# Four buffers for the adjacency sums, and each row shift in the turn of its own measure

### Which function is being tuned?

```python
h = relu(layernorm(x))                       # first stage: measure, shift, rectify
Wh = einsum('nf,hfd->hnd', h, W)             # 8 heads of 64
e_src, e_dst = Wh . a1, Wh . a2
att = softmax(where(adj > 0, leaky_relu(e_src + e_dst.T), -9e15))
enc = elu(att @ Wh)                          # heads side by side
x = x + relu(relu(relu(enc @ W1.T + b1) @ W2.T + b2) @ W3.T + b3) @ W4.T + b4   # dense stage
...
adj2 = (adj + adj.T) * 0.5 + eye             # third layer: the sum adj + adj.T is made in the dense stage
```

### Which lines change?

In `project` the first chunk of x is loaded ahead of the weights, the first measure comes ahead of placing the attention heads, and each tile's shift moves from the turn after its measure, where it stood behind the next measure, to the end of the turn of its own measure. In `dense` the sums get four buffers, each with its semaphore, in place of two; one of them is the scratch tile, so the ACT step that loads its table writes to another tile.

```diff
             with nc.allow_non_contiguous_dma(reason="attention columns"):
                 ...
+            load_x(0)
             sp.dma_start(w_sb, weight.rearrange("(k p) n -> p k n", p=P)).then_inc(w_in, 16)
-            for c in range(4):
+            for c in range(1, 4):
                 load_x(c)
...
+            measure(0)
             place_heads()
-            measure(0)
+            shift(0)
             measure(1)
-            shift(0)
+            shift(1)
             for t in range(2, NT + 4):
                 if t < NT:
                     measure(t)
-                if t - 1 < NT:
-                    shift(t - 1)
                 if t - 2 < NT:
                     keep_turned(t - 2)
...
                 if t >= 4:
                     keep_d(t - 4)
+                if t < NT:
+                    shift(t)
...
-    adj_in, mean = m.f32(168, 3, N), m.f16(192, 2, N)
+    adj_in, mean = m.f32(168, 3, N), [m.f16(192, N), m.f16(196, N), m.f16(98, N), m.scratch[:, :].bitcast(F16)]
...
                     sp.wait_ge(added, t + 1)
-                    sp.dma_start(mean_rows[tile_rows(t), :], mean[:, t % 2, :]).then_inc(mean_stored[t % 2], 16)
+                    sp.dma_start(mean_rows[tile_rows(t), :], mean[t % 4]).then_inc(mean_stored[t % 4], 16)
...
-            act.activation(m.scratch[:, 0:1], m.minus_half[:, :], ACT.Copy)
+            act.activation(y2[:, 0:1], m.minus_half[:, :], ACT.Copy)
...
-                    wait(dve, mean_stored[t % 2], 16 * (t // 2))
-                    dve.scalar_tensor_tensor(mean[:, t % 2, :], adj_in[:, t % 3, :], 1.0, m.adj_t[:, t, :], ALU.mult, ALU.add,
+                    wait(dve, mean_stored[t % 4], 16 * (t // 4))
+                    dve.scalar_tensor_tensor(mean[t % 4], adj_in[:, t % 3, :], 1.0, m.adj_t[:, t, :], ALU.mult, ALU.add,
```

More of the change, by code:

```diff
@@ L691, in dense @@
         beta_in, shifted, added = sem("beta_in"), sem("shifted"), sem("added")
-        adj_landed, mean_stored = [sem(f"adj_landed{k}") for k in range(3)], [sem(f"mean_stored{k}") for k in range(2)]
+        adj_landed, mean_stored = [sem(f"adj_landed{k}") for k in range(3)], [sem(f"mean_stored{k}") for k in range(4)]
         block = ctx.enter_context(nc.Block())
@@ L720, in _ @@
                 sp.wait_ge(stored[lane], NT // 4 * 16)
-            for lane in range(2):
-                sp.wait_ge(mean_stored[lane], NT // 2 * 16)
+            for lane in range(4):
+                sp.wait_ge(mean_stored[lane], NT // 4 * 16)
         @block.gpsimd
```

### What does the profiler show before the change?

The page is one execution under the profiler, slowest core; times in us unless marked ns, Lnnn a source line. Parts: engine busy times, 40 slices in busy tenths (PEclk is TensorE's granted clock), DMA queues, the critical chain, the costliest instruction groups (busy, mean ns, idle before and its releaser), DMA issues. The chain is left out here.

```text
span 2322.5 us, 29904 instructions
## 1 busy us (share of the span) xinstructions
PE 1969.0 (85%) x9067; PEld 873.7 (38%) x9067; DVE 1470.3 (63%) x4333; ACT 1121.6 (48%) x1299; POOL 341.8 (15%) x526
## 2 busy tenths in 40 slices
PE   5799999997555799999997388888888949999999
PEld 3432222222223344444443144443443424444444
DVE  3228999994456767766661698888888847122311
ACT  2467777772114233333333888888888625211100
POOL 1001111110631011111111001001010036000210
PEclk6699999998877899999998699999999979999999
DMA  4340101003661000000002300000000046020001
GB/s 181 138 149 0 37 0 37 1 0 106 267 229 49 13 30 26 31 31 31 31 29 105 109 11 21 21 11 21 10 21 19 10 159 221 0 95 0 0 32 41
DMA packets 59746, 135.03 MB, mean 58 GB/s; under 512 B 7720, under 2 KB 14760, under 8 KB 55528
## 3 DMA queue, kind: packets, MB, share of 16 engines
q1 hardware_dynamic: 59088, 131.64, 16.1%
q10 hardware_dynamic: 544, 2.16, 0.3%
HBM read 94.92 MB, written 38.86 MB: 58 GB/s over the span
## 5 line engine op out<-in xcount | busy, mean ns | idle before, releaser
L601 DVE SCALAR_TENSOR_TENSOR arena<-arena,scratch 128x1024 f32<-128x1024 f32 x256 | 312.9, 1285 | 69.1 <-ACT arena L578 69.1
L578 ACT ACTIVATE arena<-arena,scratch 128x1024 f32<-128x1024 f32 x256 | 273.0, 1138 | 84.1 <-PE banks L650 84.1
L644 PE MATMUL banks<-arena,scratch 128*64 128x512 f32 x1024 | 240.1, 608 | 19.4 <-DVE arena L601 12.6
L1354 PE MATMUL banks<-arena 128*128 128x512 f16 x768 | 177.2, 385 | 22.2 <-DVE arena L1177 22.2
L1768 PE MATMUL banks<-arena 128*128 128x512 f16 x768 | 175.0, 379 | 5.9 <-DVE arena L1545 5.8
L1688 ACT ACTIVATE scratch<-arena 128x2048 int8<-128x2048 f32 x80 | 159.9, 1999 | 32.5 <-DVE arena L1562 30.1
L1694 ACT ACTIVATE scratch<-arena 128x2048 int8<-128x2048 f32 x80 | 159.9, 1998 | 1.6
L644 PEld LDWEIGHTS banks<-arena,scratch 128*64 128x64 f32 x1024 | 68.7, 138 | 188.2 <-issue 127.5
L1805 PE MATMUL banks<-arena 128*128 128x512 f16 x512 | 114.9, 383 | 10.2 <-ACT arena L1714 10.2
L650 PE MATMUL banks<-arena,ones 128*32 128x512 f32 x1024 | 123.1, 598 | 0.0
L1354 PEld LDWEIGHTS banks<-arena 128*128 128x128 f16 x768 | 74.8, 99 | 115.1 <-DVE arena L1177 24.8
(11 more groups left out here) (324 smaller groups left out, 3307.1 us busy)
## 6 DMA issues: line engine op xcount, KB each, us to landing
arena<-in_adj_t SPq DMA_DIRECT2D x16, 1024.0 KB, 4.8
arena<-in_adj SPq DMA_DIRECT2D x16, 1024.0 KB, 8.7
mean_rows<-arena SPq DMA_DIRECT2D x16, 512.0 KB, 5.6
x_rows<-arena SPq DMA_DIRECT2D x32, 256.0 KB, 3.3
y_rows<-arena SPq DMA_DIRECT2D x32, 256.0 KB, 2.0
arena<-y_rows SPq DMA_DIRECT2D x32, 256.0 KB, 3.0
arena<-mean_rows SPq DMA_DIRECT2D x16, 512.0 KB, 5.8
arena<-u_rows SPq DMA_DIRECT2D x3, 2048.0 KB, 9.2
```

What stands on the lines that cost most here:

```text
L578: act.activation(weights[:, slot * 4 + q, :], u_all[r % 2][:, q, :], ACT.Exp, bias=bias).then_inc(exp_done, 1)
L601: dve.scalar_tensor_tensor(w, w, d_at(m.dst_floor, t, quad * 4 + q), m.adj_t[:, t, half * HALF:(half + 1) * HALF], ALU.max, ALU.mult).then ...
L644: pe.matmul(ps_sum[pair][64 * q:64 * q + 64, c * BANK:(c + 1) * BANK], own[:, slot, (2 * pair + q) * HD:(2 * pair + q + 1) * HD], weights[ ...
L1354: last = pe.matmul(ps_x, at[:, g % 2, a, j * P:(j + 1) * P], xf[:, 4 * g + j, b, :], start=first and a == b, stop=final and a == 1)
```

### How long did it take before?

| what | us |
|---|---|
| median of 3 runs | 2329.88 (2327.01 to 2331.13) |
| the profiled execution | 2324.35, span 2322.5 |
| PE busy | 1969.0 (85% of the span) |
| DVE busy | 1470.3 (63%) |
| ACT busy | 1121.6 (48%) |
| POOL busy | 341.8 (15%) |
| first stage up to the feature matmuls | 0 to 96.35 |
| dense stage, first matmul to the next stage's first DVE step | 559.59 to 682.33 |

### What happened to the run time?

The edit saved 1.6% of the run time.

The changed kernel takes 2291.38 us (median of 4 runs, 2287.91 to 2296.93) against 2328.45 us before (2326.49 to 2331.13): a ratio of 0.9842, 95% interval 0.9819 to 0.9865, or 37 us less. The forecast was 2313 us in a range of 2299 to 2320.

A forecast was written before the change was run, and what follows sets the result against it. In both changed stages the order of the queues, not an engine's speed, was taken to set the end. First stage 11 + dense stage 5 = 16 us off 2329.9; predicted 2313 us, range 2299 to 2320.

The forecast's parts named there:

- The serial turn and its 0.8 us: First stage, tiles 2 to 15: measure leaves the serial loop, about 0.8 us less a turn, some 9.8 us over twelve turns.
- The clock held at its level of before: First loop: TensorE's granted clock is 0.52; the sum of 16 us includes nothing for a rise.
- a rise, worth up to 15 us more: First loop: busier turns might lift TensorE's clock to 1.0, halving its 3 us a turn; chance 0.25.
- forecast 1.5: First stage's opening: x ahead of the weights and one shift earlier may give 1.5 us.
- Nothing behind the loop takes it back: Feature matmuls, TensorE busy 53.8 of 54.0 us, simply start earlier; the first stage's gain of about 11 us is kept.
- The dense stage, 5 us: Dense stage: four buffers turn store waits into load waits; 1.5 to 2 us in groups one, three, four, little in two.
- The way to the slower side: Slower GpSimd bias additions and crowded queue cost the dense stage 10 us, later clock rise 5 us: 2334 us; slower 0.03.

### Why the forecast had the direction and not the size

**The main cause.** The kernel became 37 us faster because the first loop's turns (from the rectification of one tile to that of the next) fell from 5.12 to 2.99 us. Of these 2.13 us only 0.8 are the measure that left the serial chain; 1.3 us are TensorE's clock, which ran at half rate in the old loop (granted 0.52, the same groups of matmuls 1.11 + 1.89 us long) and at full rate in the new (granted 1.00, 0.66 + 1.05 us). The runs fill a table of order against clock, us per turn:

| | half clock | full clock |
|---|---|---|
| shift behind the next measure (old) | 5.12 (before) | 3.79 (old order, idle time filled with unused transposes) |
| shift ahead of the next measure (new) | 4.33 (new order, first four turns after a pause) | 2.99 (after) |

Down a column the order is worth 0.8 us; along a row the clock is worth 1.3. TensorE waited 1.98 us per turn for the rectified tile in the old loop and waits 1.2 us in the new one. Filling the old loop's wait with transposes that nobody reads brought the full clock and a kernel of 2307.91 us against 2325.36, with no other change; so it is TensorE's idleness in the turn that loses the clock, and the order works mostly by removing idleness. The length of the wait and its share of the turn changed together in these runs, so they do not tell which of the two counts. The new order alone, with the old opening and two buffers, took 2298.64 us against the same 2325.36, and the new opening alone, with x loaded ahead of the weights, 2321.56.

The Trainium skill, in "TensorE: Matmul & The Clock Gate", section "Part 1: The HAM clock gate (the "warmup" mystery)", says that the throttled rate is the default and that activity releases it, between 1.2 and 2.4 GHz. The traces agree: the same twelve matmuls take 1.11 + 1.89 us at a granted 0.50 and 0.66 + 1.05 us at 1.00, and more work in TensorE's wait moved the old loop from the one to the other.

**The serial turn and its 0.8 us: right.** The forecast read the turn as one chain through four engines and the measure as 0.8 us of it. Both columns of the table confirm it. Its count is a little high: twelve turns at 5.12 - 4.33 = 0.79 us are 9.5 us and not 9.8, and eleven of the twelve had a measure; and 2329.9 - 16 is nearer 2314 than the 2313 that was written.

**The clock held at its level of before: this step failed.** The forecast's sum took the granted 0.52 as a property of the loop and put the clock at nothing; a rise, worth up to 15 us more, stood beside the sum with a chance of 0.25. It happened, and it was worth 15 to 16 us: the price was right, the level in the sum wrong. In the first stage 26.6 us went, against 11 forecast: 2.2 up to the rectification of tile 3 (at 29.90 before, 27.71 after; forecast 1.5), 22.5 in the 12 turns from there to the last (58.38 before, 35.88 after), 1.9 from there to the feature matmuls (8.07 and 6.16). Eleven turns with a measure at 0.8 us are 9 us of this, and the part ahead of tile 3 is 2; the remaining 15 to 16 us are the clock. Had the sum taken the clock as full it would have been 2313 - 15 = 2298 us. That lies just outside the range too, at its lower end: the range had no room for the rise that the forecast itself had priced.

The trace before held a hint. Its loop kept the full clock for about two turns (3.80 and 4.09 us long) and then lost it:

```profile
29.90 0.81 ACT L376 ACTIVATE arena<-arena,norm 128x512 f32<-128x512 f32 x1 [4.23 <-DVE norm L307]
30.77 0.66 PE L416 MATMUL banks<-eye,arena 128*128 128x128 f32 x4 [2.09 <-ACT arena L376]
...
33.70 0.81 ACT L376 ACTIVATE arena<-arena,norm 128x512 f32<-128x512 f32 x1 [2.99 <-DVE norm L307]
...
37.79 0.81 ACT L376 ACTIVATE arena<-arena,norm 128x512 f32<-128x512 f32 x1 [3.27 <-DVE norm L307]
...
38.66 1.11 PE L416 MATMUL banks<-eye,arena 128*128 128x128 f32 x4 [1.98 <-ACT arena L376]
```

So its level was not settled by the work alone, and a change of 0.8 us in TensorE's wait could well decide it.

**Nothing behind the loop takes it back: right.** The forecast let the feature matmuls simply start earlier. From the start of the first to that of the last it takes 55.2 us before and 55.3 after: the earlier start is kept.

**The dense stage, 5 us: right in sum.** The forecast had the waits for stores turn into waits for the last load of each group of four sums, landing some 2 us earlier. With the four buffers alone the kernel took 2319.08 us, a ratio of 0.9979 (0.9967 to 0.9992), and the stage is 4.0 us shorter in the full change. As foreseen the wait moved from the store to the fourth load of each group: 43.8 us of waits for stores before, 40.6 us of waits for these loads after, because the sync queue issues that load behind the group's output stores (the load of the second group's last tile goes out 62.8 us into the stage after and 63.0 us before). Counted from the stage's first matmul, the four groups of sums end 2.2, 1.6, 3.1 and 3.9 us earlier. By group that is a gain of 2.2, a loss of 0.6, and gains of 1.5 and 0.8 us: the forecast of 1.5 to 2 us in the first, third and fourth held for two of them.

**The way to the slower side: did not happen.** The forecast feared slower bias additions on GpSimd and a later rise of the clock in the feature matmuls. The sixteen bias additions took 27.80 us before and 27.81 after, and the feature matmuls ran at full clock as before (their first sixteen took 7.13 us in both).

**What stays open.** About 6 us of the 36.5 between the two profiled executions lie in stages that the change does not touch. For the 3.2 us behind the dense stage the scatter between runs covers it. The 2.8 us lie in the attention stage, which took 460.5 us from the first feature matmul to its end in the profile after, and 462.9 to 464.0 in the six others. Two short stretches of it make the difference: in both the same matmuls, after the same wait, run faster, as they do at a higher clock; before and then after:

```profile
346.06 5.35 PE L644 MATMUL banks<-arena,scratch 128*64 128x512 f32 x16 [2.15 <-ACT arena L584]
...
551.35 3.58 PE L662 MATMUL banks<-arena,scratch 128*128 128x512 f32 x4 [1.41 <-DVE arena L619]
```

```profile
318.32 3.65 PE L646 MATMUL banks<-arena,scratch 128*64 128x512 f32 x16 [2.15 <-ACT arena L586]
...
523.61 1.96 PE L664 MATMUL banks<-arena,scratch 128*128 128x512 f32 x4 [1.41 <-DVE arena L621]
```

The sixteen take 5.35 us in all six other profiles, the four 3.45 to 3.75. Whether the change brings this about or the one profiled execution, the fastest of its kernel's four, had it by chance is not shown.

### What carries over to other kernels?

In a loop that hands one tile through several engines in turn, look at TensorE's granted clock and at how long it idles per turn: where the clock is at half, a step taken out of the chain can pay twice, by its own length and by the clock. A forecast should then price the turn at both levels, and give its range room for both, instead of copying the level of before into the sum. A cheap test is to fill TensorE's wait with matmuls that nobody reads: here it made the old loop 17 us faster and priced the clock by itself. More buffers help only up to the next thing in the same queue: here the waits for stores became waits for loads, and the stage won 4 us of 123.

### What did the runs show of the hardware?

The granted-clock column can be wrong for a whole loop. With the four dense buffers alone the first loop's windows row (granted clock third from the end) reads 1.00, while its transposes and products last as long as at half clock:

```profile
36.00:92.00 56.00, 34.98 (x156) 21.71 (x156) 19.30 (x65) 18.30 (x21) 7.39 (x20) 1.00 0.21 76
```

```profile
46.21 1.12 PE L416 MATMUL banks<-eye,arena 128*128 128x128 f32 x4 [1.98 <-ACT arena L376]
47.26 1.89 PE L423 MATMUL banks<-arena 128*16 128x128 f32 x8
```

The mean over an execution is no safer: of sixteen executions of the kernel before, seven give a mean granted clock of 0.948 to 0.950 and nine 0.931 to 0.938, with median times of 2326.1 and 2325.2 us. The length of a known group of matmuls (1.11 or 0.66 us here) is the safer reading. The Trainium skill warns of this in "TensorE: Matmul & The Clock Gate", section "Seeing it yourself": it calls the clock events of a trace unreliable at times. This trace agrees.

The old loop has no fixed level of the clock. In the profile before it fell to half at about 36 us and stayed there up to the last tile; with the opening alone it ran one turn at full clock and fell again; with the four dense buffers alone it came back after eleven turns of the same kind at half clock, without any change in TensorE's wait:

```profile
82.15 1.11 PE L416 MATMUL banks<-eye,arena 128*128 128x128 f32 x4 [1.98 <-ACT arena L376]
...
87.28 0.66 PE L416 MATMUL banks<-eye,arena 128*128 128x128 f32 x4 [1.98 <-ACT arena L376]
```

The new order held the full clock from tile 3 to the end of the loop in both traces without a pause, and, brought to half clock by a pause of 18.77 us, was back at full after four turns. The waits of TensorE in the two orders are 1.98 and 1.18 us a turn at half clock.
